# Four of 17 probability tiles multiplied with the values in three fp32r passes, with a longer ring and a longer lead of the exponentials

### What is the reference?

```python
# 32 query heads, 4 key/value heads, head size 128, 4352 keys
hidden = concatenate([context, latents])
q, k, v = latents @ Wq, hidden @ Wk, hidden @ Wv      # split into heads
scores = einsum('bqhgd,bkhd->bhgqk', q, k) / sqrt(128)
attn = softmax(scores, axis=-1)                       # over 4352 keys
out = einsum('bhgqk,bkhd->bqhgd', attn, v)
x = x + out.reshape(b, q_len, 4096) @ Wo
```

### Which lines change?

Tiles 2, 6, 10 and 14 of each pair but the last are multiplied in three fp32r passes. For them ACT makes the exponential a second time, rounded to fp32r, POOL subtracts it from the fp32 one, and the values of these tiles are split by ACT and DVE once for each of the 4 value heads. The ring of exponentials has four tiles, and shift and exponential run two tiles ahead of PE's values. The sums' row and the reciprocals share one buffer, the constants are rounded once at the start of the kernel, and x is loaded a second time for the output projection instead of being kept in memory.

```diff
+SPLIT_STEPS = (2, 6, 10, 14)
+SPLIT = len(SPLIT_STEPS)
-KEEP = 3
+KEEP = 4
+AHEAD = 2
...
-        v = a.sb("v", [P, KV])
+        v = a.sb("v", [P, 2 * P * (J - SPLIT)])
+        v_hi = a.sb("v_hi", [P, 2 * P * SPLIT], F32R)
+        v_lo = a.sb("v_lo", [P, 2 * P * SPLIT], F32R)
+        probs_hi = a.sb("probs_hi", [P, 2, W], F32R)
+        probs_lo = a.sb("probs_lo", [P, 2, W], F32R)
...
-        inverse = a.sb("inverse", [P, W])
+        inverse = sum_row
...
         def act_exp(act, n, j, first=False, last=False):
...
             act.activation(probs[j % KEEP], rows[j], ACT.Exp, scale=SCALE).then_inc(exp_done, 1)
+            if j in SPLIT_STEPS and not last:
+                i = SPLIT_STEPS.index(j)
+                if i > 0:
+                    act.wait_ge(pv_done, J * n + SPLIT_STEPS[i - 1] + 1)
+                elif not first:
+                    act.wait_ge(pv_done, J * (n - 1) + SPLIT_STEPS[-1] + 1)
+                act.activation(probs_hi[:, :, :], rows[j], ACT.Exp, scale=SCALE).then_inc(probs_hi_ready, 1)
...
         def act_slot(act, n, u, g, first=False, last=False):
...
-                if j + 1 < J:
-                    act_exp(act, n, j + 1, not has_prev, not has_next)
+                if j + AHEAD < J:
+                    act_exp(act, n, j + AHEAD, not has_prev, not has_next)
+                if u == 0 and j + 2 in SPLIT_STEPS:
+                    act_values(act, g, j + 2)
...
-                act_exp(act, n + 1, 0)
+                for j in range(AHEAD):
+                    act_exp(act, n + 1, j, last=last and u == 2)
...
+        def pool_low(pool, n, j):
+            pool.wait_ge(exp_done, J * n + j + 1)
+            pool.wait_ge(probs_hi_ready, SPLIT * n + SPLIT_STEPS.index(j) + 1)
+            pool.tensor_tensor(probs_lo[:, :, :], probs[j % KEEP], f32(probs_hi[:, :, :]), ALU.subtract).then_inc(low_by_pool, 1)
...
                     pool_add(pool, n, j, not has_prev)
+                    if j in SPLIT_STEPS:
+                        pool_low(pool, n, j)
...
         def dve_slot(dve, n, u, g, first=False, last=False):
...
-                if j + 1 < J:
-                    dve_shift(dve, n, j + 1)
+                if j + AHEAD < J:
+                    dve_shift(dve, n, j + AHEAD)
...
-        def pe_values(pe, n, j, values, first):
+        def pe_values(pe, n, j, values, first, last_slot):
...
+            if j in SPLIT_STEPS and not last_slot:
+                if values is not None:
+                    pe.wait_ge(v_lo_ready, SPLIT * values + SPLIT_STEPS.index(j) + 1)
+                pe.wait_ge(low_by_pool, SPLIT * n + SPLIT_STEPS.index(j) + 1)
+                for t in range(2):
+                    at = slice(split_columns(j).start + t * P, split_columns(j).start + (t + 1) * P)
+                    last = three_pass(pe, o_ps[:, :], v_hi[:, at], v_lo[:, at], probs_hi[:, t, :], probs_lo[:, t, :],
+                                      False, False)
+                last.then_inc(pv_done, 1)
+                return
             pe.wait_ge(exp_done, J * n + j + 1)
...
         def load_first_pair(sp, i):
+            if i == 3:
+                sp.dma_start(x_sb[:, :, :], x).then_inc(x_in, 16)
             weights.load_half(sp, i // 2, i % 2)
...
+                pool.tensor_copy(ident_r[:, :], eye)
+                pool.tensor_copy(ones_r[:, :], one)
```

More of the change, by code:

```diff
@@ L201, in dve_lo, with project_keys_values @@
                               ALU.subtract).then_inc(self.lo_ready, 1)
-def project_keys_values(nc, x, ctxT, wk, wv, wq, x_sb, hT_hi, hT_lo, ident, ones, k_drams, v_dram, wq_drams, shared):
+def project_keys_values(nc, x, ctxT, wk, wv, wq, hT_hi, hT_lo, ident, ones, k_drams, v_dram, wq_drams, shared):
     with ExitStack() as ctx:
         a = Alloc(nc, ctx, "kv_")
+        x_sb = a.sb("x", [P, QT, HIDDEN])
         w_raw = a.sb("w_raw", [P, KT, KVH * D])
@@ L491, in starts_piece, with plain_columns, split_columns, value_runs @@
     return j == 0 or j in ENDS
-def cross_attention(nc, wq_drams, k_drams, v_dram, hT_hi, hT_lo, ident, ones, oT_dram, shared, proj, last_pair):
+def plain_columns(j0, j1):
+    back = sum(s < j0 for s in SPLIT_STEPS)
+    return slice(2 * P * (j0 - back), 2 * P * (j1 - back))
+def split_columns(j):
+    i = SPLIT_STEPS.index(j)
+    return slice(2 * P * i, 2 * P * (i + 1))
+def value_runs(i):
+    runs, start = [], ENDS[i - 1] if i else 0
+    for j in range(start, ENDS[i]):
+        if j in SPLIT_STEPS:
+            if start < j:
+                runs.append((start, j))
+            runs.append((j, j + 1))
+            start = j + 1
+    if start < ENDS[i]:
+        runs.append((start, ENDS[i]))
+    return runs
+def cross_attention(nc, wq_drams, k_drams, v_dram, hT_hi, hT_lo, ident, ident_r, ones_r, oT_dram, shared, proj, last_pair):
     with ExitStack() as ctx:
@@ L506, in cross_attention @@
         kT_hi, kT_lo = shared.r
-        v = a.sb("v", [P, KV])
+        v = a.sb("v", [P, 2 * P * (J - SPLIT)])
[3 more added lines that the diff above has]
+        probs_lo = a.sb("probs_lo", [P, 2, W], F32R)
         more_rows = a.sb("rows", [P, J - ENDS[0], 2, W])
         rows = [carve(shared.f, 2 * W * j, 2, W) for j in range(ENDS[0])] + [more_rows[:, j] for j in range(J - ENDS[0])]
-        probs = [carve(shared.stage, 2 * W * i, 2, W) for i in range(2)] + [a.sb("probs", [P, 2, W])[:, :, :]]
+        probs = [carve(shared.stage, 2 * W * i, 2, W) for i in range(2)] + [a.sb(f"probs{i}", [P, 2, W])[:, :, :] for i in range(2)]
         w_hi = a.sb("w_hi", [P, KT, 2 * D], F32R)
@@ L519, in cross_attention @@
         sum_lo = a.sb("sum_lo", [P, W], F32R)
-        ident_r = a.sb("ident_r", [P, P], F32R)
-        ones_r = a.sb("ones_r", [P, P], F32R)
-        rounded = a.sem("rounded")
         max_q = a.sb("max_q", [P, W // P], F32R)
         o_raw = a.sb("o_raw", [P, W])
-        inverse = a.sb("inverse", [P, W])
+        inverse = sum_row
         o_out = shared.out[:, :, :].rearrange("p h n -> p (h n)")
@@ L535, in cross_attention @@
         v_in = [a.sem(f"v_in{i}") for i in range(len(ENDS))]
+        v_hi_ready = a.sem("v_hi_ready")
+        v_lo_ready = a.sem("v_lo_ready")
+        v_last = f32(w_hi[:, :, :]).rearrange("p k n -> p (k n)")
+        v_last_in = a.sem("v_last_in")
+        probs_hi_ready = a.sem("probs_hi_ready")
+        low_by_pool = a.sem("low_by_pool")
         q_done = a.sem("q_done")
@@ L589, in load_values, with load_last_values, values_loaded @@
         def load_values(sp, g, i):
-            at = piece_columns(i)
-            sp.dma_start(v[:, at], v_dram[bass.ds(g, 1)].rearrange("g p t d -> (g p) (t d)")[:, at]).then_inc(v_in[i], 16)
+            source = v_dram[bass.ds(g, 1)].rearrange("g p t d -> (g p) (t d)")
+            for j0, j1 in value_runs(i):
+                to = f32(v_lo[:, split_columns(j0)]) if j0 in SPLIT_STEPS else v[:, plain_columns(j0, j1)]
+                sp.dma_start(to, source[:, 2 * P * j0:2 * P * j1]).then_inc(v_in[i], 16)
+        def load_last_values(sp):
+            for j in SPLIT_STEPS:
+                sp.dma_start(v_last[:, split_columns(j)], v_dram[KVH - 1, :, 2 * j:2 * j + 2, :].rearrange("p t d -> p (t d)")).then_inc(v_last_in, 16)
+        def values_loaded(i, g):
+            return 16 * len(value_runs(i)) * (g + 1)
         def store_o(sp, n, par):
@@ L600, in sync_slot @@
                 load_weight(sp, n + 3)
+            if last and u == 2:
+                sp.wait_ge(q_done, PAIRS)
+                load_last_values(sp)
             if not has_next:
@@ L643, in act_row @@
                 act.wait_ge(exp_done, J * (n - 1) + j + 1)
+                if j in SPLIT_STEPS:
+                    act.wait_ge(probs_hi_ready, SPLIT * (n - 1) + SPLIT_STEPS.index(j) + 1)
             act.activation(rows[j], s_ps[:, 2 * b:2 * b + 2, :], ACT.Copy).then_inc(row_ready, 1)
@@ L662, in act_exp, with act_values @@
             act.activation(probs[j % KEEP], rows[j], ACT.Exp, scale=SCALE).then_inc(exp_done, 1)
+            if j in SPLIT_STEPS and not last:
+                i = SPLIT_STEPS.index(j)
+                if i > 0:
[3 more added lines that the diff above has]
+                act.activation(probs_hi[:, :, :], rows[j], ACT.Exp, scale=SCALE).then_inc(probs_hi_ready, 1)
+        def act_values(act, g, j):
+            i = piece_of(j)
+            act.wait_ge(v_in[i], values_loaded(i, g))
+            act.activation(v_hi[:, split_columns(j)], f32(v_lo[:, split_columns(j)]), ACT.Copy).then_inc(v_hi_ready, 1)
         def act_sum(act, n):
@@ L699, in _ @@
                     act_query(act, 1, 1)
-            act_exp(act, 0, 0, True)
+            for j in range(AHEAD):
+                act_exp(act, 0, j, True)
             slots(act, act_slot)
@@ L760, in _ @@
         def _(pool):
-            pool.tensor_copy(ident_r[:, :], ident[:, :]).then_inc(rounded, 1)
-            pool.tensor_copy(ones_r[:, :], ones[:, :]).then_inc(rounded, 1)
             pool.sem_inc(o_ready, 1)
@@ L803, in dve_shift, with dve_values @@
```

(59 more changed lines are left out.)

### Where does the old version spend its time?

One profiled execution on the slowest core, in us unless ns is written; L12 is line 12 of the kernel. 1 busy time (PEld: TensorE's weight loads), 2 busy tenths in 40 slices (PEclk: granted clock), 3 DMA queues, 4 the chain that ended last, 5 costly groups with the idle time before them and its releaser, 6 DMA issues. The chain is left out here.

```text
span 2005.9 us, 26987 instructions
## 1 busy us (share of the span) xinstructions
PE 1965.8 (98%) x9725; PEld 1519.4 (76%) x9725; DVE 1222.2 (61%) x1294; ACT 951.1 (47%) x1015; POOL 810.0 (40%) x362
## 2 busy tenths in 40 slices
PE   9999999999999999999999999998999999999998
PEld 7887888876666666666666666545899999999886
DVE  4312221157877777877777877787756666666555
ACT  3112110055665655665665665664635544455442
POOL 2444320016766767766767766783000000000200
PEclk9999999999999999999999999999999999999999
DMA  8888873430123210321112210015735554444462
GB/s 306 305 311 324 325 292 147 147 123 1 48 95 106 71 49 6 110 98 63 49 48 95 79 61 1 6 58 188 272 137 189 188 185 178 176 176 178 145 235 88
DMA packets 72225, 283.86 MB, mean 142 GB/s; under 512 B 6400, under 2 KB 24320, under 8 KB 56512
## 3 DMA queue, kind: packets, MB, share of 16 engines
q1 hardware_dynamic: 72128, 282.65, 38.7%
HBM read 212.89 MB, written 69.73 MB: 141 GB/s over the span
## 5 line engine op out<-in xcount | busy, mean ns | idle before, releaser
L718 POOL TENSOR_TENSOR xa_sums<-xa_sums,stage 128x1024 f32<-128x1024 f32 x150 | 362.8, 2419 | 39.1 <-ACT stage L662 33.1
L916 PE MATMUL xa_o_ps<-stage,xa_v 128*128 128x512 f32 x768 | 360.4, 592 | 4.0 <-ACT stage L662 4.0
L782 DVE TENSOR_TENSOR xa_peak<-xa_s_ps,xa_peak 128x1024 f32<-128x1024 f32 x224 | 273.1, 1219 | 71.6 <-PE xa_s_ps L115 70.8
L113 PE MATMUL xa_s_ps<-xa_qT_hi,split 128*128 128x512 f32 x544 | 304.2, 559 | 5.7 <-issue 3.0
L644 ACT ACTIVATE xa_rows<-xa_s_ps 128x1024 f32<-128x1024 f32 x208 | 213.4, 1026 | 101.9 <-DVE xa_peak L782 70.1
L803 DVE TENSOR_TENSOR xa_rows<-xa_rows,xa_r_ps 128x1024 f32<-128x1024 f32 x208 | 248.2, 1195 | 0.0
L916 PEld LDWEIGHTS xa_o_ps<-stage,xa_v 128*128 128x128 f32 x768 | 143.6, 189 | 115.7 <-issue 98.6
L718 POOL TENSOR_TENSOR xa_sums<-xa_sums,xa_probs 128x1024 f32<-128x1024 f32 x75 | 179.0, 2386 | 124.7 <-ACT xa_probs L662 122.1
L115 PE MATMUL xa_s_ps<-xa_qT_hi,split 128*128 128x512 f32 x544 | 214.9, 395 | 0.0
L114 PE MATMUL xa_s_ps<-xa_qT_lo,split 128*128 128x512 f32 x544 | 213.0, 392 | 0.0
L662 ACT ACTIVATE stage<-xa_rows 128x1024 f32<-128x1024 f32 x144 | 152.4, 1060 | 65.4 <-DVE xa_rows L803 57.7
(11 more groups left out here) (305 smaller groups left out, 4599.8 us busy)
## 6 DMA issues: line engine op xcount, KB each, us to landing
pair_raw<-in_w_qk SPq DMA_DIRECT2D x15, 2048.0 KB, 7.7
pair_raw<-in_w_gv SPq DMA_DIRECT2D x15, 2048.0 KB, 7.8
kv_w_raw<-in_wq SPq DMA_DIRECT2D x16, 1024.0 KB, 7.9
wq_hi_scratch<-x_hT_hi SPq DMA_DIRECT2D x16, 1024.0 KB, 4.1
wq_lo_scratch<-x_hT_lo SPq DMA_DIRECT2D x16, 1024.0 KB, 5.0
full<-in_wo SPq DMA_DIRECT2D x16, 1024.0 KB, 5.3
pair_raw<-in_w_out SPq DMA_DIRECT2D x16, 1024.0 KB, 5.0
xa_w_hi<-wq_hi_scratch SPq DMA_DIRECT2D x15, 1024.0 KB, 4.8
```

The source lines that it names most:

```text
L113: pe.matmul(out, w_hi, m_hi, start=first, stop=False)
L718: pool.tensor_tensor(sums[:, :, :], sums[:, :, :], probs[j % KEEP], ALU.add).then_inc(added, 1)
L782: dve.tensor_tensor(peak[:, :, :], s_ps[:, 2 * b:2 * b + 2, :], peak[:, :, :], ALU.max).then_inc(peak_done, 1)
L916: last = pe.matmul(o_ps[:, :], v[:, at], probs[j % KEEP][:, t, :], start=j == 0 and t == 0, stop=j == J - 1 and t == 1)
```

### How fast was the old version?

| | before |
|---|---|
| median of 3 runs | 2005.69 us (2005.5 to 2009.59) |
| the profiled execution: its own time / its span | 2007.68 us / 2005.9 us |
| PE busy | 1965.8 us (98%) |
| DVE busy | 1222.2 us (61%) |
| ACT busy | 951.1 us (47%) |
| POOL busy | 810.0 us (40%) |
| values of the cross attention on PE (L916), 768 + 320 records | 360.4 + 150.6 us |
| granted PE clock, all 40 slices | 9 tenths or more |

### What was predicted before the run?

TensorE, busy 803.44 of 810 us where the change acts, was taken as the bound. The sum was 2005.7 - 19.8 + 3 + 0.8 = 1989.7 us; the forecast was 1989.5 us, between 1984.5 and 1999, with chance 0.90 of faster.

### What happened to the run time?

| | before | changed |
|---|---|---|
| median of 6 runs | 2005.6 us | 2020.0 us (2014.77 to 2025.4) |
| profiled execution: own time / span | 2007.68 / 2005.9 us | 2014.77 / 2013.0 us |

A forecast was written before the change was run, and what follows sets the result against it.

The forecast's parts named there:

- Each split step saves 0.33 us of PE's 3.11: TensorE's values: six fp32r matmuls take 1.39 us instead of 1.72 for plain fp32; 60 split steps take 19.8 us off.
- The split of the values should hide: Splitting the values of the four tiles for each value head was expected to hide, with no time added to the sum.
- The second exponential on ScalarE lies off the path: Cross attention, ScalarE: about 1.06 us more work a split step, said to lie mostly off TensorE's path.
- GpSimd's last subtraction comes 0 to 0.4 us late: Tile 14 of each slot: first three subtractions in time, the last costs 0 to 0.4 us a slot, some 3 us in all.
- The strongest way named to the other side: GpSimd's large operations at 2.6 us make the last subtraction over 2 us late in 15 slots: about 2018 us; slower overall 0.06.
- The constant copies and the second load of x cost next to nothing: Two constant copies before the first load add under 1 us (0.8 in the sum); the second load of x should hide.

### Why was the prediction wrong?

The forecast was 1989.5 us, faster; measured were 2020.0 us, slower, at a ratio of 1.0062.

- *Each split step saves 0.33 us of PE's 3.11.* It held where nothing else delayed TensorE: split steps take 2.74 us, 0.37 less, which would be 22 us over 60 steps.
- *The split of the values should hide.* This step failed, and it is the main cause. The prediction gave it no time, and asked only how busy VectorE was. With the split left out for the later three of the four value heads, the kernel went from 1.0062 to 0.9995 of the time before. With all the work kept, and three of the four tiles split where GpSimd idles, it went to 0.9990. In the changed kernel VectorE first waited up to 1.3 us for ScalarE's copy of the values; then its subtraction of two SBUF tiles, 0.41 to 0.43 us where no GpSimd operation was running at its start, took up to 2.48 us beside GpSimd's add. The slots that held it took 62.94 us, not 59.38. The slow subtraction weighs more than the wait: with the score row copied ahead of the second exponential the wait fell to 0.38 us at most, and two of the three slots still took 62.9 us. Without this cost the kernel is about as fast as before; that it is not faster lies mainly in the next step.
- *The second exponential on ScalarE lies off the path.* It failed too. In step 8 ScalarE makes it (1.04 us) ahead of the score row that TensorE's next scores need, while VectorE's four reciprocals (0.95 us each) bring its work to 3.07 us a step. Steps 7 and 8 lost 0.13 and 0.81 us, so an ordinary slot kept 0.55 us of 1.46. Copying the row first gave only 0.24 us a slot, as the next waits showed. Step 10 lost its gain, and had it back when the reciprocals were cut to an eighth of their columns; steps 13 and 14 grew, where TensorE waited for GpSimd's subtraction. With the row first and the later heads' split left out, though, the kernel took 0.9971 of the time before, faster than before.
- *GpSimd's last subtraction comes 0 to 0.4 us late.* In the changed kernel TensorE never waits for it, as the other waits delay TensorE more. With the values split for the first head only, the row first and reciprocals cut to an eighth, step 13 lost 0.42 us. That is near the estimate, but partly by luck: with the row first, GpSimd's first subtraction of the slot starts 1.23 us later, and it has no pause behind that. What it would cost without that order is not shown. The strongest way named to the other side was slow GpSimd operations; its subtraction took 2.40 us in the median, as long as an add before, so that this way's 2018 us lies close to the measured time is chance.
- *The constant copies and the second load of x cost next to nothing.* They held. TensorE's first matmul starts 0.6 us later than before, and x lands 7.3 us after its load is issued at 1418.1 us, well ahead of its first use at 1463.2 us.
- *Ring and lead were given no price.* With all tiles plain, TensorE waited 1.31 us for the copy of a score tile at the start of slot 14, the slot of the last new scores, where it had waited 0.18 us before, and the slot took 1.10 us more. By the code, this start has no query work to cover it, and the lead of two puts a second shift ahead of its first peak. Slot 15, the last, took 1.62 us more, but that is not shown to be theirs: with the same ring and lead, the values split for the first head only and the row first, it took 44.50 us beside 44.43 before.

The profiled runs differ by 7.1 us and the medians by 14.4, as the profiled run of the kernel before lies 2.1 us above its median and that of the changed kernel 5.2 us below its own. The granted clock goes along with that: of the changed kernel's six runs, the two at a mean clock of 0.994 (the profiled one) and 0.995 took 2014.77 and 2016.97 us, and the four at 0.991 and 0.992 took 2019.05 to 2025.4 us. What lowered it is not known: the other five runs have no trace, so this rest is not settled. With all tiles plain the kernel still took 1.0035 of the time before: in its trace slots 14 and 15 make 2.7 us, and 6.6 us are lost ahead of the cross attention. This last loss is not shown to be the change's, as six other kernels with the same code there reached the first query projection at 385.61 to 389.51 us, beside 386.79 before and 393.42 with all tiles plain.

### What carries over to other kernels?

Work that is put on an engine with a quarter of its time free must be checked at the step where it lands: what stands behind it in that engine's order, and who waits for that. Operations of VectorE on two SBUF tiles belong where GpSimd is idle, and a gain on TensorE (PE) is worth what the tightest step of the other engines allows, since taking one wait away uncovers the next.

### What did the runs show of the hardware?

VectorE's 256-column subtraction with both inputs in SBUF took 0.41 to 0.43 us where no GpSimd operation was running at its start. For the later heads of the changed kernel it took 1.23 to 2.48 us where one was, ending 0.28 to 0.29 us after it; GpSimd's subtraction behind it then took up to 2.59 us, with a median of 2.40. VectorE's shift and peak, with one operand in PSUM, kept their 1.2 us beside GpSimd. The Trainium skill, GPSIMD Engine Reference, section Specifications, says that GpSimd shares its SBUF interfaces with VectorE and contends with its instructions that have two SBUF inputs. The trace agrees: here VectorE's subtraction did not end before the whole GpSimd operation had.

The granted clock fell behind a wait, but not behind each wait like it. At the start of slot 14 of the changed kernel PE waited 2.06 us, and the next values took 3.25 us instead of 1.90; the granted clock of that stretch was 0.93, between 1.00 around it, and some of it thus ran at the lower level of 1.2 GHz:

```profile
1280.15 1.90 PE L1013 MATMUL xa_o_ps<-stage,xa_v 128*128 128x512 f32 x4
1284.11 0.50 PE L113 MATMUL xa_s_ps<-xa_qT_hi,split 128*128 128x512 f32 x1 [2.06 <-ACT full L695]
...
1285.90 3.25 PE L1013 MATMUL xa_o_ps<-stage,xa_v 128*128 128x512 f32 x4
```
```profile
1275.00:1300.00 25.00, 22.93 (x78) 14.45 (x77) 18.63 (x17) 18.77 (x20) 19.97 (x11) 0.93 0.00 1
```

In the trace of the kernel whose values are split only once, PE waited just as long at the same place; the clock stayed at 1.00, and the next values took 1.88 us. So the wait alone did not lower it:

```profile
1274.15 0.50 PE L113 MATMUL xa_s_ps<-xa_qT_hi,split 128*128 128x512 f32 x1 [2.06 <-ACT full L698]
...
1275.64 1.88 PE L1016 MATMUL xa_o_ps<-stage,xa_v 128*128 128x512 f32 x4
```
